# Softmax weights through PSUM and end-row sums in the transposes' bank, in a graph attention edge pass

## What was changed

The exponential is taken twice: into a tile of its own PSUM bank (`weight`), which VectorE's multiply then reads, and into the gathered rows as before. The column numbers stay in SBUF. The end sums lose their own bank and share that of the two transposes (`turned`). They become entries of the list (`ends`), both belong to the step before last, and stand behind pair 3 of that step and behind pair 0 of the last one. TensorE waits for `maxima` ahead of the first of them, and for ScalarE's copy of the second ahead of the score transpose.

```diff
--- before.py
+++ after.py
@@ -451,10 +451,10 @@
 
 
 
-WEAVE = (("product", 0), ("late", 2), ("score", 0), ("up", 0), ("product", 1), ("top", 0), ("late", 3),
-         ("score", 1), ("weigh", 0), ("product", 2), ("tail", 0), ("score", 2), ("product", 3), ("tail", 1),
+WEAVE = (("product", 0), ("late", 2), ("score", 0), ("up", 0), ("product", 1), ("top", 0), ("late", 3), ("ends", 0),
+         ("score", 1), ("weigh", 0), ("product", 2), ("tail", 0), ("ends", 1), ("score", 2), ("product", 3), ("tail", 1),
          ("score", 3), ("turn", 0))
-ACT_WEAVE = (("late", 2), ("weigh", 0), ("late", 3), ("tail", 0), ("tail", 1))
+ACT_WEAVE = (("late", 2), ("weigh", 0), ("late", 3), ("ends", 0), ("tail", 0), ("ends", 1), ("tail", 1))
 PAIRS = G // 2
 QBUFS = 2
 LANES = 4
@@ -518,8 +518,10 @@
         turned = ps("turned", [P, 512])
         pst = turned[0:G * H, 0:P]
         psm = turned[:, P:P + G * H]
+        pse = turned[:, P + G * H:P + G * H + QC]
         psa = ps("sums", [P, SUMS * BANKED])
-        pse = ps("end_sums", [P, 512])
+        apart = ps("apart", [P, 512])
+        weight = apart[:, P:P + G * H]
 
         s_clear = sem("cleared")
         s_idx = [sem(f"idx{i}") for i in range(4)]
@@ -539,10 +541,9 @@
         for m in range(PAIRS):
             dve_steps += [f"sel{m}", f"value{m}"]
         dve_p.begin(dve_steps)
-        pe_p.begin([f"q{m}" for m in range(PAIRS)] + ["score_t", "max_t"] 
-                   + [f"sums{j}" for j in range(HALF)] + ["ends0"] + [f"sums{j}" for j in range(HALF, G)] + ["ends1"])
-        act_p.begin(["weights"] + [f"acc{j}" for j in range(HALF)] + ["ends0"]
-                    + [f"acc{j}" for j in range(HALF, G)] + ["ends1"])
+        pe_p.begin([f"q{m}" for m in range(PAIRS)] + ["score_t", "max_t"]
+                   + [f"sums{j}" for j in range(G)] + ["ends0", "ends1"])
+        act_p.begin(["weights", "weights_kv"] + [f"acc{j}" for j in range(G)] + ["ends0", "ends1"])
 
         def fill(sems, depth, turn):
 
@@ -564,7 +565,7 @@
 
         def owner_of(what, turn, begun):
 
-            if what == "late":
+            if what in ("late", "ends"):
                 return later(turn, -2) if begun >= 2 else None
             return later(turn, -1) if begun >= 1 else None
 
@@ -687,7 +688,7 @@
             v = nc.vector
             v.memset(zeros[:, :], 0.0).then_inc(s_clear, 1)
             v.memset(blank[:, :], 0.0).then_inc(s_clear, 1)
-            v.memset(pse[:, :], 0.0).then_inc(s_clear, 1)
+            v.memset(turned[:, :], 0.0).then_inc(s_clear, 1)
             dve.wait_ge(s_clear, CLEARED)
 
             def spread_of(turn, first=False):
@@ -755,14 +756,15 @@
                     if not earliest:
                         pe_p.wait(dve, later(turn, -1), f"sums{2 * m + 1}")
                     at = 2 * m
+                    if m == 0:
+                        act_p.wait(dve, turn, "weights")
                     dve_p.tick(v.tensor_tensor(sel[:, at:at + 2, :], bc(keep["cols"][:, :].unsqueeze(1), [P, 2, P]),
                                                bc(tab[:, turn[0], 2 * m:2 * m + 2, 0:1], [P, 2, P]),
                                                ALU.is_equal), turn, f"sel{m}")
-                    if m == 0:
-                        act_p.wait(dve, turn, "weights")
                     values = kv[:, turn[0], 2 * m:2 * m + 2, D:KV].rearrange("p j (h d) -> p j h d", h=H)
                     dve_p.tick(v.tensor_tensor(values, values,
-                                               bc(kv[:, turn[0], 2 * m:2 * m + 2, KV:KV + H].unsqueeze(3), [P, 2, H, DH]),
+                                               bc(weight[:, 2 * m * H:2 * (m + 1) * H]
+                                                  .rearrange("p (j h) -> p j h", h=H).unsqueeze(3), [P, 2, H, DH]),
                                                ALU.mult), turn, f"value{m}")
 
             spread_of((0, None, 0), True)
@@ -830,12 +832,14 @@
                     elif what == "product":
                         ahead_of(turn, m, places, begun)
                     elif what == "turn":
+                        if begun >= 2:
+                            act_p.wait(pe, later(turn, -2), "ends1", beside=s_clear)
                         dve_p.wait(pe, turn, f"score{PAIRS - 1}", beside=s_clear)
                         pe_p.tick(t.transpose(pst, score[:, turn[0] % 2, :], keep["ident"][:, :]), turn, "score_t")
                     elif owner_of(what, turn, begun) is not None:
                         rest(owner_of(what, turn, begun), what, m, places, is_first(owner_of(what, turn, begun)))
 
-            def rest(turn, what, m, places, earliest=False):
+            def rest(turn, what, m, places, earliest=False, after=None):
                 lane = turn[0] % 2
                 if what == "top":
                     dve_p.wait(pe, turn, "top", beside=s_clear)
@@ -848,21 +852,23 @@
                         act_p.wait(pe, turn, f"acc{2 * m - 1}")
                     elif not earliest:
                         act_p.wait(pe, later(turn, -1), f"acc{G - 1}")
+                    if m == 0:
+                        act_p.wait(pe, turn, "weights_kv")
                     for j in (2 * m, 2 * m + 1):
                         pe_p.tick(t.matmul(psa[:, bass.ds(place[j % 2], QC)], sel[:, j, :], kv[:, turn[0], j, D:ROW],
                                            start=False, stop=True, skip_group_check=True), turn, f"sums{j}")
-                    if m % 2 == 1:
-                        half = m // 2
-
-                        if half:
-                            act_p.wait(pe, turn, "ends0")
-                        elif not earliest:
+                elif what == "ends":
+                    if m:
+                        act_p.wait(pe, turn, "ends0")
+                    else:
+                        dve_p.wait(pe, after or later(turn, 1), "maxima")
+                        if not earliest:
                             act_p.wait(pe, later(turn, -1), "ends1")
-                        for q in range(HALF):
-                            j = half * HALF + q
-                            mm = t.matmul(pse[32 * q:32 * q + 2, 0:QC], tab[:, turn[0], j, 2:4], kv[:, turn[0], j, D:ROW],
-                                          start=True, stop=True)
-                        pe_p.tick(mm, turn, f"ends{half}")
+                    for q in range(HALF):
+                        j = m * HALF + q
+                        mm = t.matmul(pse[32 * q:32 * q + 2, :], tab[:, turn[0], j, 2:4], kv[:, turn[0], j, D:ROW],
+                                      start=True, stop=True)
+                    pe_p.tick(mm, turn, f"ends{m}")
 
             for bank in range(SUMS):
                 t.matmul(psa[:, bank * BANKED:bank * BANKED + QC], zeros[:, 0:P], zeros[:, 0:QC], start=True, stop=True,
@@ -870,11 +876,17 @@
             for m in range(QBUFS):
                 spread_q((0, None, 0), m, q_at((0, None, 0), m), True)
             groups_of(pe, body)
-            rest(later(LAST_TURN, -1), "late", 2, {})
+            before = later(LAST_TURN, -1)
+            rest(before, "late", 2, {})
             rest(LAST_TURN, "top", 0, {})
-            rest(later(LAST_TURN, -1), "late", 3, {})
-            for m in range(PAIRS):
+            rest(before, "late", 3, {})
+            rest(before, "ends", 0, {})
+            rest(LAST_TURN, "tail", 0, {})
+            rest(before, "ends", 1, {})
+            for m in range(1, PAIRS):
                 rest(LAST_TURN, "tail", m, {})
+            rest(LAST_TURN, "ends", 0, {}, after=LAST_TURN)
+            rest(LAST_TURN, "ends", 1, {})
 
         @block.scalar
         def _(act):
@@ -906,8 +918,9 @@
                     wait_beside(act, s_clear, s_table[lane_], value if k is None else k * 64 + value)
                     places[0] = columns_at(turn, 0)
                     dve_p.wait(act, turn, "below")
+                    act_p.tick(s.activation(weight, below[:, :], ACT.Exp, scale=SCALE), turn, "weights")
                     act_p.tick(s.activation(kv[:, turn[0], :, KV:KV + H], below[:, :].rearrange("p (j h) -> p j h", h=H),
-                                            ACT.Exp, scale=SCALE), turn, "weights")
+                                            ACT.Exp, scale=SCALE), turn, "weights_kv")
                 elif what in ("tail", "late"):
                     for j in (2 * m, 2 * m + 1):
                         place = places[0] if j == 0 and 0 in places else columns_at(turn, j)
@@ -918,13 +931,11 @@
                         pe_p.wait(act, turn, f"sums{j}")
                         s.copy(acc[:, bass.ds(at, QC)], psa[:, bass.ds(bank, QC)])
                         act_p.tick(s.copy(psa[:, bass.ds(spent, QC)], blank[:, :]), turn, f"acc{j}")
-                    if m % 2 == 1:
-                        half = m // 2
-                        pe_p.wait(act, turn, f"ends{half}")
-                        if turn[0] % 2 == 0 and half == 0:
-                            room_for_ends(turn)
```

(20 more changed lines are left out.)

## What the kernel has to compute

```python
for l in range(2):                                # 6250 nodes, 100000 edges and one self loop per node
    xn = layernorm(h)
    q, k, v = xn @ wq, xn @ wk, xn @ wv           # (n, 8 heads, 32), each with a bias
    scores = einsum('ehd,ehd->eh', q[dst], k[src]) * 32 ** -0.5
    m  = segment_max(scores, dst)
    ex = exp(scores - m[dst])
    z  = segment_sum(ex, dst)
    agg = segment_sum((ex / z[dst])[:, :, None] * v[src], dst)
    h = h + agg.reshape(n, 256) @ wo + bo
    h = h + gelu(layernorm(h) @ w1 + b1) @ w2 + b2
```

## Where the time went without the edit

| | |
|---|---|
| median of 3 runs | 5060.25 us (5054.11 to 5080.55) |
| profiled execution, its own time | 5062.22 us |
| span of the profiled execution | 5060.5 us |
| TensorE busy / VectorE busy / ScalarE busy / GpSimd busy | 3804.9 (75%) / 3230.2 (64%) / 1688.3 (33%) / 1985.0 us (39%) |
| busy from 1300 to 1500 us, inside the first edge pass | TensorE 147.37, VectorE 140.23, ScalarE 86.34, GpSimd 117.34 of 200 us |
| DMA there | 59% of the engines' time, 169 GB/s |
| steps begun from 1000 to 1500 us (loads of `edge_rel`, one a step) | 35 |

### Its profile

The page is one execution under the profiler, slowest core; times in us unless marked ns, Lnnn a source line. Parts: engine busy times, 40 slices in busy tenths (PEclk is TensorE's granted clock), DMA queues, the critical chain, the costliest instruction groups (busy, mean ns, idle before and its releaser), DMA issues. The chain is left out here.

```text
span 5060.5 us, 82525 instructions
## 1 busy us (share of the span) xinstructions
PE 3804.9 (75%) x17048; PEld 2547.9 (50%) x17048; DVE 3230.2 (64%) x7299; ACT 1688.3 (33%) x4755; POOL 1985.0 (39%) x1938
## 2 busy tenths in 40 slices
PE   2775777778777775899986777677777765888678
PEld 1443444444444442777763444444444433777567
DVE  4775767777767675555545777677777766666511
ACT  0112444444444441222213444444444441222112
POOL 2114665665555550000015666565666540000012
PEclk8997989998888887999997989899989987999889
DMA  3225665666565551111125666565655541222111
GB/s 73 85 86 164 177 174 166 185 178 176 165 170 173 160 153 54 42 62 52 59 71 166 174 175 179 163 174 164 181 171 175 171 138 35 88 75 80 48 38 40
DMA packets 357834, 640.43 MB, mean 127 GB/s; under 512 B 107755, under 2 KB 199981, under 8 KB 357594
## 3 DMA queue, kind: packets, MB, share of 16 engines
q0 software_dynamic: 140144, 457.44, 30.9%
q1 hardware_dynamic: 217610, 182.03, 12.3%
HBM read 570.14 MB, written 69.95 MB: 126 GB/s over the span
## 5 line engine op out<-in xcount | busy, mean ns | idle before, releaser
L673 POOL DMA_INDIRECT edge_kv<-kv,edge_idx x1664 | 1783.8, 1072 | 1198.6 <-PE edge_end_sums L863 475.1
L852 PE MATMUL edge_sums<-edge_kv,edge_sel 128*128 128x272 f32 x3328 | 1064.1, 446 | 602.3 <-ACT edge_sums L920 374.6
L805 PE MATMUL edge_q<-qc,edge_spread 128*128 x3328 | 975.3, 419 | 168.5 <-DVE edge_kv L715 91.9
L852 PEld LDWEIGHTS edge_sums<-edge_kv,edge_sel 128*128 128x128 f32 x3328 | 629.0, 207 | 895.0 <-issue 793.6
L919 ACT COPY acc<-edge_sums x1664 | 641.5, 386 | 1279.0 <-PE edge_sums L852 450.7
L805 PEld LDWEIGHTS edge_q<-qc,edge_spread 128*128 128x128 f32 x3328 | 638.7, 207 | 421.9 <-issue 340.8
L920 ACT COPY edge_sums<-edge_blank 128x272 f32 x1664 | 660.3, 397 | 0.7 <-PE edge_end_sums L863 0.4
L715 DVE TENSOR_TENSOR edge_kv<-edge_kv,edge_q 128x512 f32<-128x512 f32 x832 | 557.7, 670 | 104.2 <-PE edge_q L805 57.3
L764 DVE TENSOR_TENSOR edge_kv<-edge_kv 128x512 f32<-128x512 f32 x832 | 565.6, 680 | 8.8 <-ACT edge_kv L909 8.5
L722 DVE TENSOR_REDUCE edge_score<-edge_kv 128x16 f32<-128x512 f32 x832 | 560.3, 673 | 0.2
L737 DVE TENSOR_TENSOR_SCAN edge_up<-edge_flags,edge_turned 64x128 f32<-64x128 f32 x208 | 85.6, 411 | 468.1 <-PE edge_turned L834 292.7
(11 more groups left out here) (367 smaller groups left out, 4150.2 us busy)
## 6 DMA issues: line engine op xcount, KB each, us to landing
edge_rel<-step_rel SPq DMA_DIRECT2D x208, 256.0 KB
edge_kv<-kv,edge_idx POOLq DMA_INDIRECT x1664
edge_flags<-step_flags SPq DMA_DIRECT2D x416, 32.0 KB
picked<-last_picked SPq DMA_DIRECT2D x25, 513.0 KB
kv<-first_kv_out SPq DMA_DIRECT2D x25, 512.0 KB
kv<-middle_kv_out SPq DMA_DIRECT2D x25, 512.0 KB
end_rows<-edge_ends SPq DMA_DIRECT2D x416, 8.5 KB
h<-first_h SPq DMA_DIRECT2D x25, 256.0 KB
```

The lines of the kernel that those rows point to most:

```text
L673: nc.gpsimd.indirect_dma_start(kv[:, turn[0], j, 0:KV], None, dram["kv"], bass.IndirectOffsetOnAxis(ap=idx[:, turn[0], j:j + 1], axis=0)). ...
L805: mm = t.matmul(psq[m % QBUFS][:, j % 2, :], spread[:, turn[0] % 2, j * P:(j + 1) * P], qc[:, bass.ds(at[j % 2], D)], start=True, stop=True)
L852: pe_p.tick(t.matmul(psa[:, bass.ds(place[j % 2], QC)], sel[:, j, :], kv[:, turn[0], j, D:ROW], start=False, stop=True, skip_group_check=T ...
```

## Forecast, written ahead of the run

VectorE does most of each edge-pass step but waits for TensorE's score transpose. Saving 0.38 us a step, less 0.2 us for the maxima wait, nets 0.18 us times 208, 37 us: 5,025 us, range 4,955 to 5,105.

## Timing with the edit

Change in run time: +13.3%.

The change makes the kernel slower: 5739.77 us median of 10 runs (5710.96 to 5764.49) against 5061.47 us (5037.97 to 5095.79) for the kernel before. The ratio is 1.133, with a 95% interval of 1.1297 to 1.1363.

A forecast was written before the change was run, and what follows sets the result against it.

The forecast's parts named there:

- 0.38 us a step: Edge passes, TensorE ahead of the score transpose: moving end sums away saves 0.6 us in about 40 of 63 steps.
- the price of the later release: Buffers of gathered rows and tables are released up to half a step later; named within the strongest way to slower.
- bad case: Later buffer release plus maxima wait delaying q matmuls: 0.4 us lost in each of 208 steps, 5,143 us; slower chance 0.23.
- The wait for the maxima: New wait on TensorE: holds back its register loads and the next q matmuls, estimated at 0.2 us a step.
- room that is free: Between the sums of pairs 0 and 1, TensorE waits for ScalarE's copies anyway, 109.9 us over 63 steps.

## Afterwards

### Why the prediction was wrong

The prediction was 5,025 us, 0.7% faster. The kernel took 5739.77 us, 13.3% slower and far above the range of 4,955 to 5,105 us.

The main cause: the two groups of end sums are what releases the two halves of a step's buffers for the next gathers. The change puts them 3.1 us apart (the median from 800 to 1700 us), where they had been 6.1 us apart, about half a step. GpSimd then issues its eight gathers in one unbroken run of 10 us. From the fourth us of such a run on, TensorE's signals come late (up to 7.8 us after the record of the matmul), so VectorE stands still ahead of the scan over the transposed scores, and TensorE does not reach the end sums that release the next eight. The kernel before had such runs too, with 48% of its gathers in unbroken runs of eight or more; the change made it 97%. The number that shows it: with all of the change kept and only the second four gathers of a step held back for about half a step, the gathers went by fours and the kernel took 5091.22 us, 1.0036 times the time before (1.0005 to 1.0067). The other way round, with the kernel before left as it is and only its first four gathers released together with the second four, it took 5932 us against 5072 us.

Point by point:

- That VectorE waits for TensorE ahead of the scan was right, and the added time went there: 2.0 us a step before, 5.0 after, while a step went from 14.1 to 17.5 us. The share of this wait that the end sums caused was judged wrongly. I had read one row of this wait, 86.7 us, where its three rows come to 128.3 us, and had counted on 0.38 us a step from taking the end sums out of the way of the transpose. In the kernel with the whole change and the gathers held back, they are out of the way and the wait is 2.3 us. That gain did not appear at all.
- The step that failed is the price of the later release. I said that buffers are released up to half a step later and put the whole bad case at 0.4 us a step, 5,143 us. I looked only at whether the rows would still be there in time. They are: the multiply that needs them waited 0.2 us for data from 800 to 1700 us, against 12.1 before. What I did not ask is what the releases do to each other, and to whoever works while GpSimd issues. A step grew by 3.3 us, 8 times my bad case.
- That the multiply with the weights in PSUM costs what it did was right: 677 ns after, 680 before. The prediction gave no price for the wait for the exponential. It has moved to the instruction ahead of it and grown to 15.5 us in 51.5 steps, 0.3 us a step.
- The wait for the maxima, which I estimated at 0.2 us a step, shows as 10.1 us over all 208 steps, 0.05 us each.
- I took the 109.9 us that TensorE waits for ScalarE's copies as room that is free. After, this wait is 138.2 us in fewer steps: the copies themselves are as fast as before (386 and 395 ns), and I take it that TensorE's late signals hold them up: ScalarE waited 265.1 us ahead of its copies for "remote".
- The shared bank, the PSUM weights and the two new waits may have a part as well, but a smaller one. With the move alone the kernel took 5600 us in a single run, 140 us less than with all of the change. Which of the three it is was not tested. With the gathers in fours, all of the change costs 0.4% together.
- TensorE also runs slower after each stop. The first sums after the stop in the step shown take 2.18 us, where the same four records take 1.17 us elsewhere: the granted clock was 0.5 (1.2 GHz) from 1326.3 to 1333.1 us, after TensorE's records had stopped at 1324.8. Over the whole run it fell from 0.901 to 0.843, and with the gathers held back it was 0.91 again. So it goes with the stops. How much of the loss it adds was not measured apart.

Not settled: by what path a run of gathers on GpSimd holds up TensorE's signals and SyncE's instructions. It is not the bytes. With 1 KB a row instead of 2 KB in both kernels, the changed one is still 12.6% slower than the one before. The issuing on GpSimd and the number of rows stayed the same in those runs, which makes them the suspects, but neither was varied by itself. It is also open why the kernel with the gathers in fours is no faster than the kernel before, which has three times its share of gathers in long runs.

### What to carry to other kernels

When an instruction is moved that releases buffers, look up what its signal starts, and how far the release will stand from the next one, counted in the time that the released work takes (here four gathers of 1.25 us). The distance between two releases can be part of the tuning although nothing in the code says so, and a wait that holds the second one back can be worth 11% of the time. When a scan or a copy starts long after the record of the matmul that it needs, look at the engine that was busy all through the gap, not only at the one named as the releaser.

### What the runs showed of the hardware

- While GpSimd issues indirect gathers without a pause (one every 1.25 us, 128 rows each), short instructions of SyncE that otherwise take 0.03 us came at 0.7 us apiece or per pair, and TensorE's signals came up to 7.8 us after the matmul's record. In the two stretches of the changed kernel that were looked at, SyncE was fast again 2.2 and 1.7 us after the last gather's end on GpSimd, 0.2 and 0.6 us before its last data. In the traces of all eight kernels (500 to 2100 us) none of SyncE's 3729 short register instructions that began 2 us or more after a gather's end was slow. VectorE's and ScalarE's instructions kept their durations (673 and 386 ns).
- In the changed kernel it begins some 3.5 us into the run of gathers. With the gathers in fours SyncE's slow instructions occur too (one 1.3 us into a group), but the kernel with all of the change and fours took 5091 us: pauses of about 1.9 us after every four gathers were enough.
- The effect does not depend on the amount of data: 239 MB instead of 457 MB left the kernel before at 5029 us and the changed one at 5661 us.
